# Graph attention on one core: the Q rows move ahead of the sums in each step, and GpSimd asks for two free slots at every second group

## The chip, the cores and the metric

The kernel runs on one core of a Trainium2 chip. The metric is the device time of one execution in microseconds. Before the change it is 2591.94 us, the median of 3 runs (2590.86 to 2595.94).

## What is computed

One layer of graph attention with a residual, a batch norm over nodes and a layer norm over features. There are N = 12500 nodes with D = 128 features, E = 212500 edges sorted by destination, and 8 heads of 16 features.

```python
Q, K, V = (x @ WQ), (x @ WK), (x @ WV)            # each (N, 8, 16)
Eh = (edge_attr @ WE).reshape(-1, 8, 16)
score = K[src] * Q[dst] / sqrt(16) * Eh
score = exp(clip(score.sum(-1, keepdims=True), -5.0, 5.0))
wV = segment_sum(V[src] * score, dst)
Z  = segment_sum(score, dst)
h  = x + (wV / (Z + 1e-6)).reshape(N, D)
y  = (h - h.mean(0)) * rsqrt(h.var(0) + 1e-5) * gamma + beta
out = layernorm(x + y)
```

## The kernel before, in words

The program has three stages. A projection stage makes K and V rows for all nodes and stores them to memory as `kv_rows` (one row of 256 floats for each node). An edge stage walks over the edges. A last stage does both norms and writes the result.

**The edge stage.** The edges are cut into 416 groups of 512 (4 tiles of 128; the last group has one tile). A group is one step. 16 steps make a turn, and there are 26 turns: the first and the last are written out, the 24 between them are a hardware loop. A step does this for its group n:

- GpSimd gathers the K and V rows of the 512 sources with 4 indirect DMAs (L564), into one of 16 slots of `ring`. The first 12 groups are not gathered from `kv_rows`: their x rows are gathered early, and TensorE turns (L853) and projects (L862) them in the first ten steps. That is the lift; a step u of the first turn projects group u + 2 and turns group u + 3, and between the two ScalarE copies the turned rows out (L678).
- TensorE makes the edge product `eh_ps` (L882, 8 matmul records), the Q rows `qe_ps` of the group's window of 42 nodes (L872, 4 records), and the sums of messages and scores per node of the window, `agg_ps` (L890 and L892, 8 records each).
- VectorE multiplies K by Q (L1219) and by the edge product (L1225), reduces over the head (L1228), clips (L1230), adds the sums of the group two steps back to the result (L1161, L1162), makes a one-hot of group n + 3 (L1147), and after ScalarE's exponent weighs V (L1072).

**What sets the order.** Each engine has its own list of instructions, written out by hand, and semaphores between them. TensorE's step u is: the edge product of group u + 2, then the sums of group u, then the Q rows of group u + 2. The Q rows go into the PSUM buffer (one of two) whose first columns hold the scores of group u, so they have to come after the weighing of group u. The sums wait for the kept scores (`score_kept`) and the weighed V rows (`msg_done`). The last matmul of the sums raises `agg_ready`, the last of the Q rows raises `qe_ready`, the last of the edge product raises `eh_ready`. VectorE's L1219 waits for the gather of its group and for `qe_ready`; L1225 waits for `eh_ready`; L1161 waits for `agg_ready` of the group two steps back.

GpSimd's list in this stage is nothing but gathers and, ahead of the four of a group n from 16 on, one wait: `agg_ready` of group n - 16, after which that slot is free. Three kinds of extra work ride along in a turn on TensorE: the projection of later Q rows at step 1 (L765), the turning of score sums at step 7 (L900), and of their reciprocals at step 12 (L907).

Of the kernel before, what the change touches and what calls it, by code (L numbers as in the profile page):

```python
# [7 lines left out]
SLOTS = 16  # L8
# [23 lines left out]
def build(nc, x, xT, src, dst, dst_rows, first, first_tiles, edgeT, wq, wk, wv, we, gamma, beta, out):  # L32
# [33 lines left out]
    with ExitStack() as ctx:  # L66
# [6 lines left out]
        def sem(name):  # L73
            return ctx.enter_context(nc.semaphore(name))
# [160 lines left out]
        msg_done = sem("msg_done")  # L235
        agg_ready = sem("agg_ready")
# [64 lines left out]
        def group(t, u, k=0):  # L301

            return t + (u + k) // SLOTS, (u + k) % SLOTS, t * SLOTS + u + k
# [5 lines left out]
        def raw_of(g, j):  # L309

            room = room_of(g)
            if room >= KVB:
                return kv[:, room, j, 0:D]
            return more_raw[:, g, j * D:(j + 1) * D] if g < MORE else raw[:, g - MORE, j * D:(j + 1) * D]
# [191 lines left out]
        @block.gpsimd  # L506
        def _(pool):
            nc.gpsimd.memset(ident[:, :], 0.0).then_inc(ident_zero, 1)
            nc.gpsimd.memset(zeros, 0.0).then_inc(zeros_made, 1)
            pool.wait_ge(ident_zero, 1)  # L510
            nc.gpsimd.affine_select(out=ident[:, :], in_=ident[:, :], compare_op=ALU.not_equal, fill=1.0, base=0,
                                    pattern=[[-1, P]], channel_multiplier=1).then_inc(consts_made, 1)
            nc.gpsimd.iota(iota_i[:, :], pattern=[[1, HALF]], base=0, channel_multiplier=0).then_inc(consts_made, 1)
            nc.gpsimd.iota(steps_i, pattern=[[-PARTS, WIN]], base=-PARTS, channel_multiplier=1).then_inc(consts_made, 1)
            nc.gpsimd.iota(tile_i.rearrange("p (i w) -> p i w", w=TURNS), pattern=[[1, TP], [-SLOTS * TILES, TURNS]], base=-SLOTS * TILES, channel_multiplier=TP).then_inc(consts_made, 1)
            nc.gpsimd.iota(base_i, pattern=[[BLK, TURNS + 1], [0, SLOTS]], base=-BLK, channel_multiplier=0).then_inc(consts_made, 1)

            def stray_gathers(g):
                pool.wait_ge(st_loaded, 48 * (g + 1))
                pool.wait_ge(st_bounded, g + 1)  # L520
                pool.sem_inc(st_gathering, 1)
                for j in range(TILES):
                    for rows, ends, to in ((kv_rows, st_src, st_kv), (x, st_safe, st_x)):
                        pool.indirect_dma_start(
                            out=to[:, j, :], out_offset=None, in_=rows,
                            in_offset=bass.IndirectOffsetOnAxis(ap=ends[:, j:j + 1], axis=0),
                        ).then_inc(st_gathered, 16)

            def lift(g, landed):
                for j in range(TILES):  # L530
                    pool.indirect_dma_start(
                        out=raw_of(g, j), out_offset=None, in_=x,
                        in_offset=bass.IndirectOffsetOnAxis(ap=src_t[:, g * TILES + j:g * TILES + j + 1], axis=0),
                    ).then_inc(landed, 16)

            def strays_over():
                pool.wait_ge(st_begun, NG + 1)
                pool.wait_ge(st_stored, 16)
                for g in range(LIFT):
                    lift(g, st_gathered)  # L540

            pool.wait_ge(idx_landed[0], 16)
            for g in range(LIFT):
                if g >= 2:
                    pool.wait_ge(proj_high, PACE[g - 2])
                if room_of(g) == SLOTS - 2:
                    pool.wait_ge(setup_step, 5)
                lift(g, kv_landed[room_of(g)])
            pool.wait_ge(rel_made, 1)
            nc.gpsimd.memset(z_live[0:HEADS, :], 0.0).then_inc(z_moved, 1)  # L550

            for s in range(KVB):
                pool.wait_ge(kv_stored[s], stores_into(s))

            def gather(n):
                s = room_of(n % SLOTS)
                if n == LIFT:
                    pool.wait_ge(idx_landed[1], 16)
                if n == LIFT + SOON:
                    pool.wait_ge(idx_landed[2], 16)  # L560
                if n >= SLOTS:
                    pool.wait_ge(agg_ready, n - SLOTS + 1)
                for j in range(tiles_of(n)):
                    pool.indirect_dma_start(  # L564
                        out=kv[:, s, j, :], out_offset=None, in_=kv_rows,
                        in_offset=bass.IndirectOffsetOnAxis(ap=src_t[:, n * TILES + j:n * TILES + j + 1], axis=0),
                    ).then_inc(kv_landed[s], 16)

            for n in range(LIFT, LIFT + HEAD):
                gather(n)  # L570
            strays(pool, lambda: None, stray_gathers, strays_over)
            for n in range(LIFT + HEAD, NG):
                gather(n)

            for k in range(TURNS):
                size = size_of(k)
                for u in range(k * BLK // PIECE, (k * BLK + size - 1) // PIECE + 1):
                    pool.wait_ge(late_landed[u], 16)
                pool.wait_ge(y1_done, k + 1)
                if k >= 4:  # L580
                    pool.wait_ge(yT_ready, k - 3)
                by_tile = y_sum[:, k % 4, 0:size].rearrange("d (j p) -> d p j", j=TILES)
                cut = min(max(LIFT * PIECE - k * BLK, 0), size)
                for lo, hi in ((0, cut), (cut, size)):
                    if lo < hi:
                        y_in, x_in = (a.rearrange("d (p j) -> d p j", j=TILES) for a in (y_one[:, k % 4, lo:hi], late(k * BLK + lo, k * BLK + hi)))
                        op = nc.gpsimd.tensor_tensor(by_tile[:, lo // TILES:hi // TILES, :], y_in, x_in, ALU.add)  # L587
                op.then_inc(y_done, 1)
# [170 lines left out]
        def _(pe):  # L759
# [107 lines left out]
            def spread_q(t, u, k):  # L867
                turn, s, n = group(t, u, k)
                pe.wait_ge(win_landed[s % EARS], 16 * twice(turn, s))
                pe.wait_ge(ohT_made, n + 1)  # L870
                for j in range(tiles_of(n)):
                    last = pe.matmul(qe_ps[s % 2][:, j * P:(j + 1) * P], ohT[:, s % 4, j * P:(j + 1) * P], q_win[:, s % EARS, :], start=True, stop=True)  # L872
                last.then_inc(qe_ready, 1)
# [11 lines left out]
            def sum_range(t, u):  # L885
                _, s, n = group(t, u)
                pe.wait_ge(score_kept, n + 1)
                pe.wait_ge(msg_done, n + 1)
                for j in range(tiles_of(n)):
                    pe.matmul(msg_ps[s % 2], kv[:, room_of(s), j, D:KV], onehot[:, s % 8, j, :], start=(j == 0), stop=(j == tiles_of(n) - 1))  # L890
                for j in range(tiles_of(n)):
                    last = pe.matmul(z_ps[s % 2], score[:, s % 4, j * HEADS:(j + 1) * HEADS], onehot[:, s % 8, j, :], start=(j == 0), stop=(j == tiles_of(n) - 1))  # L892
                last.then_inc(agg_ready, 1)
# [16 lines left out]
            def edge_turn(t):  # L910
                turn = t if isinstance(t, int) else None
                left = SLOTS if turn == TURNS - 1 else 2 * SLOTS
                for u in range(SLOTS):
                    if u == 1 and turn not in (0, TURNS - 1):
                        pe.wait_ge(xq_landed, 16 * t)
                        project_q(aux_ps, xq, BLK)
                    if turn != 0:
                        if u == 7:
                            turn_z(t, t * SLOTS + LAG, QP)
                        if u == 12:  # L920
                            turn_back(t, QP)
                    if u + 2 < left:
                        edge_product(t, u, 2)
                    if turn == 0 and u + AHEAD < LIFT:
                        late_project(u + AHEAD)
                    sum_range(t, u)
                    if u + 2 < left:
                        spread_q(t, u, 2)
                    if turn == 0 and u + 1 + AHEAD < LIFT:
                        late_turn(u + 1 + AHEAD)  # L930
                    if turn == TURNS - 1 and u in IDLE:
                        keep_on(IDLE[u])
# [429 lines left out]
```

## Time and profile before

| | before |
|---|---|
| median of 3 runs | 2591.94 us |
| the profiled execution | 2592.89 us |
| its span, first to last instruction | 2591.0 us |
| busy: TensorE matmul, weight load | 2017.2, 1821.7 us |
| busy: VectorE, ScalarE, GpSimd | 1649.4, 808.3, 1617.6 us |
| mean granted TensorE clock | 0.632 |
| gathers of L564 | 1613, mean 950 ns |

The profiled execution is 0.95 us over the median. No engine is busy all the time. Busy time of a matmul is modelled at its end (a matmul's record has a measured start only), so a record of TensorE tells when a matmul was taken up and not when its result was known to others. "remote" as the end of a wait means that no record was found that ended it.

### The profile page before, as it was taken

The numbers are of one execution on the slowest core, as the hardware profiler recorded it, in microseconds if no ns is written. First come the engines' busy times: TensorE is split into PE (matmuls) and PEld (weight loads), VectorE is DVE, ScalarE is ACT, GpSimd is POOL, SyncE is SP. The second block draws the span as 40 slices with busy tenths as digits, with TensorE's granted clock in tenths as the row PEclk, the third lists the DMA queues.
The fourth block names the chain that finished last, engine by engine and source line by source line (L and its number), as shares of the span: only waits on it lengthen the run. The fifth ranks groups of instructions, "written<-read, shape, count | busy, mean of one in ns | idle before, by whom it ended". The sixth has DMA issues, their size and how long they took to land.

```text
span 2591.0 us, 43649 instructions
## 1 busy us (share of the span) xinstructions
PE 2017.2 (78%) x12749; PEld 1821.7 (70%) x12749; DVE 1649.4 (64%) x3732; ACT 808.3 (31%) x1876; POOL 1617.6 (62%) x1700
## 2 busy tenths in 40 slices
PE   8678778778778787777777777788877877787886
PEld 7567667667677677777677766677767776677775
DVE  5466666666666666666666666666666666666687
ACT  2343323323323323223233333332332332332335
POOL 7566666666666666666666666666666666666614
PEclk9785666566656566566666666655665656656577
DMA  9655555555555555555555555555555545555553
GB/s 340 224 167 164 170 171 179 159 168 184 165 164 177 166 163 176 171 163 167 175 172 175 164 172 169 164 170 175 168 161 176 180 148 180 170 176 161 172 201 105
DMA packets 190769, 451.68 MB, mean 174 GB/s; under 512 B 91454, under 2 KB 98958, under 8 KB 176656
## 3 DMA queue, kind: packets, MB, share of 16 engines
q1 hardware_dynamic: 111648, 235.56, 27.6%
q0 software_dynamic: 78960, 214.67, 27.0%
q14 instruction: 145, 1.19, 0.1%
q8 instruction: 16, 0.26, 0.0%
HBM read 420.10 MB, written 29.98 MB: 174 GB/s over the span
## 4 chain that ended last, share of the span: by engine, by line
PE 37%; DVE 29%; issue 18%; another core or an unknown queue 12%; DVEq 3%; DMA 0%; ACT 0%; SPq 0%; POOL 0%; POOLq 0%; ACTq 0%
PE eh_ps L882 11%; PE agg_ps L890 11%; DVE kq L1225 7%; DVE ssum L1228 6%; PE qe_ps L872 5%; DVE ring L1072 5%; PE agg_ps L892 4%; DVE kq L1219 4%; DVEq L1151 2%; DVE onehot L1147 2%; PE aux_ps L900 1%; DVE acc L1161 1%; DVE z_live L1162 1%; PE aux_ps L765 1%
## 5 line engine op out<-in xcount | busy, mean ns | idle before, releaser
L564 POOL DMA_INDIRECT ring<-kv_rows,src_t x1613 | 1532.5, 950 | 872.8 <-issue 417.7
L882 PE MATMUL eh_ps<-we_sb,ea 128*128 128x128 f32 x3322 | 790.0, 402 | 271.5 <-issue 192.1
L882 PEld LDWEIGHTS eh_ps<-we_sb,ea 128*128 128x128 f32 x3322 | 684.1, 298 | 327.3 <-issue 239.5
L890 PEld LDWEIGHTS agg_ps<-onehot,ring 128*128 128x128 f32 x3322 | 650.6, 286 | 206.5 <-issue 194.5
L890 PE MATMUL agg_ps<-onehot,ring 128*128 128x42 f32 x3322 | 652.9, 362 | 160.0 <-issue 102.4
L1219 DVE TENSOR_TENSOR kq<-ring,qe_ps 128x512 f32<-128x512 f32 x416 | 285.0, 685 | 742.5 <-remote 509.6
L648 ACT ACTIVATE qe_ps<-sclip 128x32 f32<-128x32 f32 x416 | 83.7, 201 | 1644.7 <-DVE sclip L1230 883.4
L1225 DVE TENSOR_TENSOR kq<-kq,eh_ps 128x512 f32<-128x512 f32 x416 | 285.8, 687 | 57.3 <-DVE kq L1219 9.2
L642 ACT ACTIVATE ohT<-ohT,ones 126x512 bf16<-126x512 bf16 x416 | 300.1, 721 | 13.5
L640 ACT ACTIVATE ohT<-rel_wide,minus_w 126x512 bf16<-126x512 bf16 x416 | 295.1, 709 | 0.1
L1228 DVE TENSOR_REDUCE ssum<-kq 128x32 f32<-128x512 f32 x416 | 285.0, 685 | 14.3
L1072 DVE TENSOR_TENSOR ring<-ring,qe_ps 128x512 f32<-128x512 f32 x416 | 281.3, 676 | 3.0 <-ACT qe_ps L648 2.9
L872 PE MATMUL qe_ps<-q_win,ohT 126*128 126x128 bf16 x1661 | 232.4, 278 | 63.2 <-issue 62.9
L892 PE MATMUL agg_ps<-onehot,score 128*8 128x42 f32 x3322 | 268.4, 246 | 5.9 <-issue 5.1
L892 PEld LDWEIGHTS agg_ps<-onehot,score 128*8 128x8 f32 x3322 | 188.3, 111 | 35.7 <-issue 6.0
L872 PEld LDWEIGHTS qe_ps<-q_win,ohT 126*128 126x128 bf16 x1661 | 127.9, 118 | 112.2 <-issue 64.9
L1147 DVE TENSOR_TENSOR onehot<-agg_ps,rel_t 128x168 f32<-128x168 f32 x416 | 137.7, 331 | 2.8
L1161 DVE TENSOR_TENSOR acc<-acc,agg_ps 128x42 f32 x416 | 83.3, 200 | 18.9 <-issue 17.4
L1230 DVE TENSOR_SCALAR sclip<-ssum 128x32 f32<-128x32 f32 x416 | 85.1, 205 | 14.5
L651 ACT ACTIVATE score<-sclip 128x32 f32<-128x32 f32 x416 | 88.5, 213 | 0.0
L1162 DVE TENSOR_TENSOR z_live<-z_live,agg_ps 8x42 f32 x416 | 77.6, 187 | 2.6
L587 POOL TENSOR_TENSOR ea<-ea,ring 128x480 f32<-128x480 f32 (+2 forms) x27 | 30.9, 1180 | 70.4 <-ACT ea L731 68.3
(159 smaller groups left out, 869.1 us busy)
## 6 DMA issues: line engine op xcount, KB each, us to landing
ea<-in_edgeT SPq DMA_DIRECT2D x104, 1024.0 KB
rel_wide<-rel_rows SPq DMA_DIRECT2D x104, 512.0 KB
ring<-kv_rows,src_t POOLq DMA_INDIRECT x1613
q_win<-q_rows SPq DMA_DIRECT2D x416, 31.5 KB
kv_rows<-ring SPq DMA_DIRECT2D x24, 512.0 KB
q_rows<-q_st SPq DMA_DIRECT2D x27, 360.0 KB
ring<-in_xT SPq DMA_DIRECT2D x12, 512.0 KB, 5.8
xs<-in_xT SPq DMA_DIRECT2D x25, 240.0 KB
```

Of the source, the lines that this page charges most:

```text
L564: pool.indirect_dma_start(out=kv[:, s, j, :], out_offset=None, in_=kv_rows, in_offset=bass.IndirectOffsetOnAxis(ap=src_t[:, n * TILES + j: ...
L640: nc.scalar.activation(ohT[:, s % 4, :], rel_wide[0:ROWS, half, s % QUAD * EG:(s % QUAD + 1) * EG], ACT.Square, bias=minus_w[0:ROWS, :]).t ...
L642: nc.scalar.activation(ohT[:, s % 4, :], ohT[:, s % 4, :], ACT.Relu, scale=-1.0, bias=ones[0:ROWS, :]).then_inc(ohT_made, 1)
L872: last = pe.matmul(qe_ps[s % 2][:, j * P:(j + 1) * P], ohT[:, s % 4, j * P:(j + 1) * P], q_win[:, s % EARS, :], start=True, stop=True)
L882: last = pe.matmul(eh_ps[s % 2][:, j * P:(j + 1) * P], ea[:, s % EARS, j * P:(j + 1) * P], we_sb[:, :], start=True, stop=True)
L890: pe.matmul(msg_ps[s % 2], kv[:, room_of(s), j, D:KV], onehot[:, s % 8, j, :], start=(j == 0), stop=(j == tiles_of(n) - 1))
L892: last = pe.matmul(z_ps[s % 2], score[:, s % 4, j * HEADS:(j + 1) * HEADS], onehot[:, s % 8, j, :], start=(j == 0), stop=(j == tiles_of(n) ...
L1072: nc.vector.tensor_tensor(v, v, wide, ALU.mult).then_inc(done, 1)
L1147: nc.vector.tensor_tensor(onehot[:, s % 8], places, rel, ALU.is_equal).then_inc(onehot_done, 1)
L1219: nc.vector.tensor_tensor(rows, kv[:, room, 0:tiles, 0:D], qe, ALU.mult).then_inc(kq_done, 1)
L1225: nc.vector.tensor_tensor(rows, rows, eh, ALU.mult).then_inc(prod_done, 1)
L1228: nc.vector.tensor_reduce(ssum[:, 0:sums], rows.rearrange("p j (h d) -> p (j h) d", d=DH), AX.X, ALU.add).then_inc(ssum_done, 1)
```

## The change

Two edits. On TensorE the Q rows of group u + 2 are put ahead of the sums of group u; the wait for the weighed V rows of group u, which both need, moves with them to the front, and the sums keep their wait for the scores. On GpSimd only every second group waits, and it waits for `agg_ready` of two groups, its own slot's and the next one's.

```diff
@@ gather(n), GpSimd
-                if n >= SLOTS:
-                    pool.wait_ge(agg_ready, n - SLOTS + 1)
+                if n >= SLOTS and n % 2 == 0:
+                    pool.wait_ge(agg_ready, n - SLOTS + 2)
@@ sum_range(t, u), TensorE
                 pe.wait_ge(score_kept, n + 1)
-                pe.wait_ge(msg_done, n + 1)
@@ edge_turn(t), TensorE
-                    sum_range(t, u)
+                    pe.wait_ge(msg_done, group(t, u)[2] + 1)
                     if u + 2 < left:
                         spread_q(t, u, 2)
+                    sum_range(t, u)
```

On TensorE, at the end of the first turn, one step before (the edge product of the group two ahead in `eh_ps1`, the sums of this group in `agg_ps1`, the Q rows of the group two ahead in `qe_ps1`):

```order
L882 MATMUL eh_ps1<-we_sb,ea 128x128 [waits prod_done]
L882 MATMUL eh_ps1<-we_sb,ea 128x128 x3
L890 MATMUL agg_ps1<-onehot,ring 128x42 [waits msg_done,score_kept]
L890 MATMUL agg_ps1<-onehot,ring 128x42 x3
L892 MATMUL agg_ps1<-onehot,score 8x42 x4
L872 MATMUL qe_ps1<-q_win,ohT 128x128 [waits ohT_made,win_landed1]
L872 MATMUL qe_ps1<-q_win,ohT 128x128 x3
```

and the same step now (the lines of the sums have become L889 and L891):

```order
L882 MATMUL eh_ps1<-we_sb,ea 128x128 [waits prod_done]
L882 MATMUL eh_ps1<-we_sb,ea 128x128 x3
L872 MATMUL qe_ps1<-q_win,ohT 128x128 [waits ohT_made,win_landed1,msg_done]
L872 MATMUL qe_ps1<-q_win,ohT 128x128 x3
L889 MATMUL agg_ps1<-onehot,ring 128x42 [waits score_kept]
L889 MATMUL agg_ps1<-onehot,ring 128x42 x3
L891 MATMUL agg_ps1<-onehot,score 8x42 x4
```

The Q rows have moved past eight matmuls (sixteen records) of sums, and the sums are the last of the step.

On GpSimd, the first groups that are gathered from `kv_rows` (three groups without a wait, then those that wait for a slot), before:

```order
L295 UNCONDITIONAL_BRANCH
L564 DMA ring<-kv_rows,src_t 128x256 x12
L564 DMA ring<-kv_rows,src_t 128x256 [waits agg_ready]
L564 DMA ring<-kv_rows,src_t 128x256 x3
L564 DMA ring<-kv_rows,src_t 128x256 [waits agg_ready]
```

and now:

```order
L295 UNCONDITIONAL_BRANCH
L564 DMA ring<-kv_rows,src_t 128x256 x12
L564 DMA ring<-kv_rows,src_t 128x256 [waits agg_ready]
L564 DMA ring<-kv_rows,src_t 128x256 x7
L564 DMA ring<-kv_rows,src_t 128x256 [waits agg_ready]
```

Eight gathers now follow one wait, where it was four.

## Rows read from the trace of the kernel before

**Rows 1.** The page, part 1: busy us, share of the span, instructions.
```profile
PE 2017.2 (78%) x12749; PEld 1821.7 (70%) x12749; DVE 1649.4 (64%) x3732; ACT 808.3 (31%) x1876; POOL 1617.6 (62%) x1700
```

**Rows 2.** Who waited for whom, GpSimd: us in total, times, longest us.
```profile
POOL ring L564 <- remote: 410.9, 223, 2.3
...
POOL ring L564 <- PE agg_ps L892: 39.6, 20, 11.8
```

**Rows 3.** Busy time by stretch: us, PE, PEld, DVE, ACT, POOL, clock, DMA, GB/s.
```profile
171.00:2475.00 2304.00, 1801.31 (x11360) 1630.50 (x11359) 1463.90 (x3323) 694.87 (x1650) 1475.20 (x1553) 0.60 0.54 170
```

**Rows 4.** Timeline, GpSimd, 1299 to 1323: start, us, instruction, idle before.
```profile
1299.32 0.94 POOL L564 DMA_INDIRECT ring<-kv_rows,src_t  x1 [1.23 <-remote]
...
1311.25 0.94 POOL L564 DMA_INDIRECT ring<-kv_rows,src_t  x1 [2.23 <-remote]
...
1322.99 0.94 POOL L564 DMA_INDIRECT ring<-kv_rows,src_t  x1 [2.05 <-remote]
```

**Rows 5.** Timeline, VectorE, the same stretch.
```profile
1314.84 0.69 DVE L1219 TENSOR_TENSOR kq<-ring,qe_ps 128x512 f32<-128x512 f32 x1
...
1317.82 0.68 DVE L1072 TENSOR_TENSOR ring<-ring,qe_ps 128x512 f32<-128x512 f32 x1
1322.89 0.69 DVE L1219 TENSOR_TENSOR kq<-ring,qe_ps 128x512 f32<-128x512 f32 x1 [4.39 <-remote]
```

**Rows 6.** Timeline, TensorE matmuls, the same stretch.
```profile
1316.38 1.77 PE L890 MATMUL agg_ps<-onehot,ring 128*128 128x42 f32 x8
1318.09 0.73 PE L892 MATMUL agg_ps<-onehot,score 128*8 128x42 f32 x8
1318.74 0.61 PE L872 MATMUL qe_ps<-q_win,ohT 126*128 126x128 bf16 x4
...
1321.56 0.49 PE L890 MATMUL agg_ps<-onehot,ring 128*128 128x42 f32 x2
1322.58 1.30 PE L890 MATMUL agg_ps<-onehot,ring 128*128 128x42 f32 x6 [0.53 <-issue]
```

**Rows 7.** Timeline, GpSimd, the first and the last gathers from `kv_rows`.
```profile
79.83 0.95 POOL L564 DMA_INDIRECT ring<-kv_rows,src_t  x1 [4.50 <-DMA kv_rows<-ring]
...
111.37 0.95 POOL L564 DMA_INDIRECT ring<-kv_rows,src_t  x1 [11.84 <-PE agg_ps L892]
...
117.39 0.94 POOL L564 DMA_INDIRECT ring<-kv_rows,src_t  x1 [1.32 <-PE agg_ps L892]
...
123.45 0.94 POOL L564 DMA_INDIRECT ring<-kv_rows,src_t  x1 [1.36 <-remote]
...
2474.65 0.94 POOL L564 DMA_INDIRECT ring<-kv_rows,src_t  x1 [2.17 <-remote]
```

**Rows 8.** Timeline, VectorE, its first step and two steps of the tail.
```profile
102.53 0.69 DVE L1219 TENSOR_TENSOR kq<-ring,qe_ps 128x512 f32<-128x512 f32 x1 [13.38 <-remote]
...
2499.55 0.67 DVE L1219 TENSOR_TENSOR kq<-ring,qe_ps 128x512 f32<-128x512 f32 x1
...
2503.03 0.67 DVE L1219 TENSOR_TENSOR kq<-ring,qe_ps 128x512 f32<-128x512 f32 x1
```

**Rows 9.** Timeline, TensorE, the first steps, with the lift.
```profile
93.23 0.58 PE L872 MATMUL qe_ps<-q_win,ohT 126*128 126x128 bf16 x4 [1.93 <-issue]
...
113.09 1.03 PE L862 MATMUL aux_ps<-w_kv,z_wide 128*128 128x256 f32 x4
113.96 1.03 PE L862 MATMUL spare_ps<-w_kv,z_wide 128*128 128x256 f32 x4
114.82 0.98 PE L890 MATMUL agg_ps<-onehot,ring 128*128 128x42 f32 x8
115.73 0.47 PE L892 MATMUL agg_ps<-onehot,score 128*8 128x42 f32 x8
116.14 0.40 PE L872 MATMUL qe_ps<-q_win,ohT 126*128 126x128 bf16 x4
```

**Rows 10.** Timeline, ScalarE, the copy between turning and projecting in the lift.
```profile
117.27 0.58 ACT L678 COPY xs<-spare_ps 128x512 f32<-128x512 f32 x1 [1.15 <-PE spare_ps L853]
```

## The prediction

> **What bounds the kernel now.** I read the page's busy shares first. No engine is full: TensorE's matmuls take 78% of the span, VectorE 64%, GpSimd 62% [rows 1]. So some chain of waits sets the time, and the question is whose. The waits of GpSimd answer it [rows 2]: 223 waits of 410.9 us ended by something of which no record was found, and 20 of 39.6 us ended by the sums. GpSimd's list here is nothing but gathers and the wait for a free slot, so all 243 are waits for a slot. Its busy time by stretch gives the pace [rows 3]: 1553 gathers in the 2304 us between 171 and 2475, that is 1.4835 us a gather, 5.934 us a group of four and 11.87 us for two groups.
>
> The timeline shows the pattern [rows 4]. GpSimd issues eight gathers, one each 1.25 us, then stands still for 2.05 to 2.23 us, and issues eight again: from 1299.32 to 1311.25 (11.93) and to 1322.99 (11.74). It ran on after its fourth gather because the next group's slot was then already free.
>
> Next, what the others do in such a stretch. VectorE starts a multiplication by Q at 1314.84 and the next one only at 1322.89, after 4.39 us of idle time [rows 5]. The Q rows that it needs were taken up by TensorE at 1318.74 for 0.61, so they were ready by about 1319.4 [rows 6]. VectorE learnt of it 3.5 us later, at the moment at which GpSimd too was let go (1322.99). **TensorE's signals came late, and bunched, and they came when GpSimd's stretch was over**: 11.64 us after its first gather. At the start of the stage it is the same with a longer stretch: GpSimd begins at 79.83 a run of 16 gathers [rows 7], Q rows are taken up at 93.23 [rows 9], and VectorE starts at 102.53 [rows 8], 22.70 after the run's first gather. Both are 1.42 to 1.45 us for each gather. I take this as the working rule: while GpSimd issues a run, most of TensorE's signals reach nobody; they arrive some 2 us after its last gather. TensorE itself goes on: behind the Q rows of 1318.74 it took up an edge product and two matmuls of the next sums (1321.56), stood 0.53, and went on at 1322.58 [rows 6].
>
> So the loop is: GpSimd issues a run, the signals come out, GpSimd finds a free slot and starts again. VectorE has two steps to do per run. In the tail, where no gather is left, a step takes 3.48 us (2499.55 to 2503.03, rows 8), so two take 7.0 and fit into 11.87. VectorE and TensorE have room; the gathers' run and its 2 us do not.
>
> **The change part by part.** The sum is made against the profiled execution, 2592.89 us, which is 0.95 over the median.
>
> *TensorE, Q rows ahead of the sums.* Nothing is added: per step the same 4 matmul records of Q rows and 8 of sums. The Q rows are taken up earlier by what stood between, 1316.38 to 1318.74, 2.36 us, and the sums later by the Q rows' 0.61 [rows 6]. Neither end of that is paid by the one who waits: the Q rows' signal was already 3.5 us early against VectorE's start, so 2.36 more are worth 0. The wait for the weighed V rows moves to the front, and behind it now wait the Q rows and the sums, both of which needed it already. The sums get 0.61 later in a stretch where they too wait for the release: 0, if they are out by then (the rival below says what if not). No queue of SP or GpSimd is passed.
>
> *GpSimd, one wait for two slots.* 200 waits in place of one for each of 400 groups; the removed wait instructions cost nothing that shows (0.30 us between gathers stays in the 1.25). All runs become eight gathers. Today they are eights and fours: 243 waits over 400 groups make 157 eights and 86 fours. The second slot's sums are one step later than the first's. If both are in the same bunch, the wait for the second costs nearly nothing. The cost of a pair is then a row's: 11.93 or 11.74, against the mean of 11.87. I take 11.93, as the pair's start now hangs on the last signal of the bunch: 194 pairs in 2304 us (2304 / 11.87), each +0.06, **+12 us**. The ends: 11.74 each time gives 194 x -0.13 = **-25**; two fours after one another, 117.39 to 123.45 [rows 7], are 6.06 each, 12.12 a pair, 194 x 0.25 gives **+48**. I take 11.93 because it is an eight, as all will be, and the nearer to the mean of the two.
>
> *The start.* Today the first waiting run begins at 111.37, on the sums of group 0. Now it needs the sums of group 1, taken up at 114.82 and 115.73 for 0.47, so out at 116.20, and with two handovers of 0.1 seen at 116.4 [rows 9]: **+5**. It then issues eight in one go while the lift is still under way. In the lift a step has a chain that a plain step lacks: ScalarE's copy of the turned rows 0.58 [rows 10], the projection 113.09 to 114.99, the sums from there to 116.20 (1.21) and the Q rows' 0.40 [rows 9], together 4.1, and four handovers of 0.1 (as between the starts of VectorE and GpSimd at the release, rows 4 and 5) make it about 4.5 us. Today fours alternate with it at a period of 6.0 to 6.06 [rows 7], and the chain's parts get through between them. With an eight, if the turned rows' signal is stuck until the run is over, the chain comes behind it: 11.6 + 4.5 = 16.1 for two steps, in place of 12.06. The 8 steps from 2 to 9 make 4 such pairs, 4 x 4.0 = **+16**. Ends: 0, if the turned rows get out early in the run; +24, if a pair pays the 4.5 and 1.5 more for a second copy and its projection's head.
>
> *The tail.* The last run begins at 2474.65 today, and what stands behind it is the consumers' way to the end. Starting a run one sum later lets the consumers be a step further when it begins; of a step's 3.48 us [rows 8] I take **-3**, with ends 0 and -6 (two halves of a pair, 5.9).
>
> Sum: +12 + 5 + 16 - 3 = +30, 2623 in the profiled execution, and less 0.95 **2622 us**. With all ends: -25 + 5 + 0 - 6 = -26 (2566) to 48 + 5 + 24 = +77 (2669).
>
> A rule that bears on GpSimd's idle time: the rows show the same gap of 2.05 to 2.23 us ahead of run after run, and VectorE let go in the same instant as GpSimd [rows 4, 5]. The Trainium skill, Perfetto Trace Analysis, section Optimization Strategy, says that one gap repeating on the engine that should be full can mean too few buffers for the next tile. By it the 2 us would be a want of slots, and to ask for two would make each run wait for a further sum, the price of the third rival below; by the rows, where two engines with different waits start together, the gap belongs to the run itself and asking for two is nearly free. My sum follows the rows.
>
> **The rivals.**
>
> *Faster: the chain of the lift gets through, and eights run at the shorter period.* Place: the turned rows (L853) at steps 2 to 9, and the release in the steady stretch. For it: some signals do pass inside a run (VectorE's start at 1314.84 lies 3.6 us after GpSimd's start at 1311.25, rows 4 and 5), the Q rows are now out 2.36 earlier and may be one of these, and the fours, the worst shape, vanish. Against it: 8 gathers hold twice as long as 4. Price: -25 + 5 + 0 - 3 = -23, **2569 us**. It decides if the turned rows' signal is out before the run's last gather, and the slots' signals come with the first of the bunch.
>
> *No change to be measured.* The steady pairs keep 11.87 and the lift's cost is one pair's 4 us: 0 + 5 + 4 - 3 = +6, or with pairs at 11.84 zero: **2592 us**, within 0.2% (5.2 us, about what a measurement of this kernel can tell from none).
>
> *Much slower: the second sum is not yet in TensorE's hands when the run ends.* TensorE stalled at 1322.58 after two of the next sums' matmuls [rows 6], so what it can take up behind a held signal is limited, and the sums are now last in the step. If a step's added work (the turn's extra matmuls at steps 1, 7 and 12) pushes the second sums past that limit, the pair pays a sum's 2.36 us and the handover, 2.5: for 3 steps in each of 24 turns 72 x 2.5 = +180, **2772 us**; for every pair 194 x 2.5 = +485, 3077. Against it: the six matmuls that were left took 1.30, within GpSimd's own 2.05 us.
>
> *Much faster: GpSimd no longer stops.* If both sums are known before its eighth gather, a run is followed at once by the next, and the most that could vanish is 2.2 us a pair; the slots' signals would have to pass in the run, which few do. At a fifth of it, 194 x 0.45 = -87, **2505 us**.
>
> That the change does not do what it says is no rival: the order of instructions shows both edits as described.
>
> **How the numbers follow.** The forecast (slower by 0.2% to 3%, its own range 2597 to 2669) gets 0.46: fours must go and a pair needs the later signal, which the rows show plainly; the lift's price is the least certain. Much slower 0.12, faster 0.23, much faster 0.04, no change 0.15. So faster 0.27, same 0.15, slower 0.58. The range leaves out the two far rivals (0.16) and reaches from the faster rival's lower end to the forecast's upper one, 2564 to 2666.
>
> **What would show it.** GpSimd's waits: 200 instead of 243, each run eight gathers, with 2.1 to 2.3 us before it. The first waiting gather at about 116, not 111.37. The stretch from 171 on: 1.49 us a gather or a little more (1.483 now). Pairs of the lift 16 us apart. VectorE's multiplication by Q still starting when GpSimd does. Wrong would be: a wait of GpSimd over 3 us in the steady stretch (the second sums are late, third rival), VectorE's starts coming well before GpSimd's (the Q rows got out, and the move is worth something), or runs of the lift at 12 us.

## The result

The changed kernel takes 2613.51 us (median of 8 runs, 2612.72 to 2616.94), the kernel before 2592.84 in the same 8 rounds: ratio 1.0083, interval 1.0072 to 1.0094. Forecast were 2622 and "slower". The profiled execution after has a span of 2613.2 us, against 2591.0.

The waits of GpSimd after the change (us in total, times, longest us), which answer to [rows 2]:

```profile
POOL ring L564 <- remote: 402.2, 185, 2.6
POOL ring L564 <- PE agg_ps L891: 72.9, 15, 17.1
```

200 waits in place of 243, as the edit says, yet 475.1 us in place of 450.5. The growth lies in the waits that name the sums, 39.6 to 72.9 us, and the longest has grown from 11.8 to 17.1. GpSimd's timeline tells when they fall (start, us, instruction, idle before); it answers to [rows 7]:

```profile
79.34 0.95 POOL L564 DMA_INDIRECT ring<-kv_rows,src_t  x1 [3.90 <-DMA kv_rows<-ring]
...
116.10 0.95 POOL L564 DMA_INDIRECT ring<-kv_rows,src_t  x1 [17.08 <-PE agg_ps L891]
...
134.06 0.94 POOL L564 DMA_INDIRECT ring<-kv_rows,src_t  x1 [8.26 <-PE agg_ps L891]
...
151.59 0.94 POOL L564 DMA_INDIRECT ring<-kv_rows,src_t  x1 [7.84 <-PE agg_ps L891]
...
187.73 0.94 POOL L564 DMA_INDIRECT ring<-kv_rows,src_t  x1 [9.12 <-PE agg_ps L891]
...
2503.93 0.94 POOL L564 DMA_INDIRECT ring<-kv_rows,src_t  x1 [2.16 <-remote]
```

Between 116.10 and 187.73 there are four runs of eight gathers. The kernel before needs for the same 32 gathers 111.37 [rows 7] to this row of its timeline:

```profile
159.44 0.94 POOL L564 DMA_INDIRECT ring<-kv_rows,src_t  x1 [1.32 <-remote]
```

So the 22.2 us between the two spans split by GpSimd's rows as follows:

- the first gather comes 0.5 us sooner (79.34 against 79.83);
- from there to the first waiting run: 36.76 against 31.54, **+5.2**;
- the four pairs of the lift: 71.63 against 48.07, **+23.6**;
- the next 1560 gathers, up to the last run: 2316.20 (187.73 to 2503.93) against 2315.21 (159.44 to 2474.65), **+1.0**; a pair takes 11.878 us, and before 11.872 by the same count from 171.45 on;
- from the last run to the end: 109.3 against 116.4, **-7.1**.

The steady stretch, 89% of the span, has hardly moved. Most of the loss, 23.6 us, lies in the 70 us of the lift, 5.2 us lie ahead of it, and 7.1 us come back at the end.

### The profile page after: what moved, and what is told of

Read it like the earlier page. It is cut to its first block, busy times and chain, and to the rows that moved or that the text cites. A ratio compares the mean times of both kernels' runs of the same rounds, so it can differ in the third digit from the quotient of the medians.

```text
span 2613.2 us, 43595 instructions
## 1 busy us (share of the span) xinstructions
PE 2092.5 (80%) x12749; PEld 1898.2 (73%) x12749; DVE 1641.2 (63%) x3732; ACT 808.6 (31%) x1876; POOL 1610.3 (62%) x1700
## 4 chain that ended last, share of the span: by engine, by line
PE 50%; DVE 20%; issue 17%; another core or an unknown queue 10%; DVEq 2%; ACT 1%; DMA 0%; POOL 0%; SPq 0%; ACTq 0%; POOLq 0%
PE eh_ps L882 18%; PE agg_ps L889 14%; PE agg_ps L891 6%; PE qe_ps L872 5%; DVE kq L1225 4%; DVE ssum L1228 4%; DVE kq L1219 3%; DVE ring L1072 3%; PE aux_ps L765 2%; DVEq L1151 2%; DVE onehot L1147 1%; PE aux_ps L899 1%; DVE acc L1161 1%; DVE z_live L1162 1%
## 5 line engine op out<-in xcount | busy, mean ns | idle before, releaser
L882 PE MATMUL eh_ps<-we_sb,ea 128*128 128x128 f32 x3322 | 841.2, 412 | 297.7 <-issue 265.1
L882 PEld LDWEIGHTS eh_ps<-we_sb,ea 128*128 128x128 f32 x3322 | 699.4, 300 | 376.4 <-issue 310.3
L889 PE MATMUL agg_ps<-onehot,ring 128*128 128x42 f32 x3322 | 687.1, 377 | 30.2 <-issue 30.1
L889 PEld LDWEIGHTS agg_ps<-onehot,ring 128*128 128x128 f32 x3322 | 666.2, 295 | 40.9 <-issue 40.9
L872 PE MATMUL qe_ps<-q_win,ohT 126*128 126x128 bf16 x1661 | 255.9, 296 | 90.3 <-issue 59.7
L891 PE MATMUL agg_ps<-onehot,score 128*8 128x42 f32 x3322 | 278.2, 250 | 35.4 <-issue 35.3
L872 PEld LDWEIGHTS qe_ps<-q_win,ohT 126*128 126x128 bf16 x1661 | 191.7, 140 | 143.9 <-issue 86.4
L891 PEld LDWEIGHTS agg_ps<-onehot,score 128*8 128x8 f32 x3322 | 193.6, 113 | 62.5 <-issue 32.0
L1230 DVE TENSOR_SCALAR sclip<-ssum 128x32 f32<-128x32 f32 x416 | 99.6, 239 | 14.5
```

Source lines behind the costliest of these rows:

```text
L882: last = pe.matmul(eh_ps[s % 2][:, j * P:(j + 1) * P], ea[:, s % EARS, j * P:(j + 1) * P], we_sb[:, :], start=True, stop=True)
```

## What a run of eight does to the lift

Theory after the result: in the lift each step needs TensorE's turned rows to reach ScalarE, and a run of eight gathers keeps that signal back until it is over. The timeline of the changed kernel, one lift pair, ScalarE and TensorE:

```profile
120.88 0.66 PE L853 MATMUL spare_ps<-ident,ring 128*128 128x128 f32 x4
121.62 1.16 PE L882 MATMUL eh_ps<-we_sb,ea 128*128 128x128 f32 x8
127.58 0.58 ACT L678 COPY z_wide<-spare_ps 128x512 f32<-128x512 f32 x1 [7.00 <-remote]
128.06 0.21 ACT L648 ACTIVATE qe_ps<-sclip 128x32 f32<-128x32 f32 x1
128.21 2.07 PE L862 MATMUL aux_ps<-w_kv,z_wide 128*128 128x256 f32 x4 [5.44 <-ACT z_wide L678]
130.08 1.91 PE L862 MATMUL spare_ps<-w_kv,z_wide 128*128 128x256 f32 x4
131.78 0.63 PE L872 MATMUL qe_ps<-q_win,ohT 126*128 126x128 bf16 x4
132.21 1.18 PE L889 MATMUL agg_ps<-onehot,ring 128*128 128x42 f32 x8
133.32 0.47 PE L891 MATMUL agg_ps<-onehot,score 128*8 128x42 f32 x8
```

The rows were turned by 121.54 (120.88 and 0.66). ScalarE stood 7.00 us and copied them at 127.58, that is 11.48 after the run's first gather at 116.10. The trace also keeps the times at which semaphores were raised, and the one that tells of these turned rows was raised at 127.55, 6.0 us after the end of their record: it is the signal that came late, not ScalarE. Only then come the projection, the Q rows and the sums, whose end at 133.79 lets GpSimd go at 134.06: 6.2 us of chain behind the release, where the forecast had 4.5. The projection alone is 1.7 us longer than the forecast's. The same execution by stretch (us, then busy time with instructions of PE, PEld, DVE, ACT, POOL; clock, DMA share, GB/s):

```profile
119.30:122.80 3.50, 3.39 (x33) 2.84 (x31) 3.14 (x8) 1.25 (x2) 2.59 (x4) 1.00 0.38 112
122.80:128.20 5.40, 0.00 (x0) 0.00 (x0) 0.26 (x2) 0.62 (x3) 2.39 (x3) 0.76 0.30 93
128.20:131.80 3.60, 3.59 (x9) 2.68 (x10) 0.69 (x1) 1.65 (x5) 0.00 (x0) 0.50 0.02 5
131.80:134.20 2.40, 2.40 (x25) 2.25 (x24) 2.03 (x4) 0.48 (x1) 0.14 (x1) 0.86 0.61 196
```

TensorE was granted its full 2.4 GHz before it fell idle for 5.4 us, and half of that, 1.2 GHz, while it projected: from the projection's start to that of the Q rows 3.57 us (128.21 to 131.78), where the kernel before took 1.73 (113.09 to 114.82, rows 9) with a clock of 1.00. The Trainium skill, TensorE: Matmul & The Clock Gate, section HAM oscillation — how this bites in real kernels, says that a wait between bursts can throttle the engine so that the next burst starts cold; these rows agree.

## Which edit, and where

**TensorE's edit alone** (GpSimd as before):

```diff
-                if n >= SLOTS and n % 2 == 0:
-                    pool.wait_ge(agg_ready, n - SLOTS + 2)
+                if n >= SLOTS:
+                    pool.wait_ge(agg_ready, n - SLOTS + 1)
```

> Only TensorE's edit: the Q rows stand ahead of the sums, GpSimd waits for one slot at each group as before. Theory (the lift is paid by GpSimd's runs of eight, and the steady stretch by GpSimd's own 1.48 us a gather, so the Q rows' place is worth nothing there): ratio to the kernel before 0.998 to 1.002, the runs of the lift still fours 6.0 to 6.6 us apart (the Q rows' 0.6 now stand ahead of the sums that GpSimd waits for), 1.48 us a gather in the steady stretch. Rival (the later sums cost by themselves): ratio 1.004 or more, with GpSimd's wait ahead of a run longer by 0.6 us. Second rival (the earlier Q rows pay, and the pair wait costs more than the 22 us that showed): ratio 0.996 or less.

Measured: 2591.47 us, ratio 0.9995 (0.9986 to 1.0004). Runs of the lift 5.9 to 6.1 us apart, 11.876 us for eight gathers from 172 on. By itself the move of the Q rows is worth nothing, as the theory has it.

**GpSimd's edit alone** (TensorE's order as before):

```diff
-                if n >= SLOTS:
-                    pool.wait_ge(agg_ready, n - SLOTS + 1)
+                if n >= SLOTS and n % 2 == 0:
+                    pool.wait_ge(agg_ready, n - SLOTS + 2)
```

> Only GpSimd's edit: runs of eight gathers, one wait for two slots; TensorE's order is the old one. Theory (the runs of eight hold back the turned rows of the lift): pairs of the lift some 17 us apart, a little less than the 17.3 to 18.8 of the changed kernel because the sums that GpSimd waits for stand ahead of the Q rows; steady pairs 11.87; ratio to the kernel before 1.005 to 1.010. Rival (the two edits make the cost together): ratio under 1.004 and pairs of the lift under 14 us.

Measured: 2646.26 us, ratio 1.0207 (1.0193 to 1.0221). Pairs of the lift 17.1 to 17.6 us, as expected, but the ratio is more than twice the upper end. The miss is in the steady stretch: 12.016 us a pair in place of 11.878, over 195 pairs 27 us. So the two edits do not add: alone the one costs 53 us and the other nothing, together they cost 21. The Q rows' place buys back over 30 us of what the pair wait costs. (Besides the 27 us, the four pairs of the lift take 69.28 us against 48.07 before, and the first waiting run is 4.5 us later behind the first gather.)

Where the 27 us come from stands in the waits by place in the turn. GpSimd's mean wait ahead of groups 6 and 0 of a turn is 2.83 and 2.49 us (24 of each), against 2.28 and 2.25 in the changed kernel; the other six differ by 0.16 or less. 24 times 0.55 and 0.24 make 19 of the 27 us; the rest is spread too thin to attribute. The pair at 6 waits for the sums of step 7, where score sums are turned (L900, now L899), the pair at 0 for those of step 1, where later Q rows are projected. One such run with the pair wait and the old order, GpSimd, TensorE and VectorE:

```profile
1410.89 0.94 POOL L564 DMA_INDIRECT ring<-kv_rows,src_t  x1 [2.12 <-PE agg_ps L892]
...
1419.65 0.95 POOL L564 DMA_INDIRECT ring<-kv_rows,src_t  x1 [0.31 <-issue]
1420.89 1.77 PE L890 MATMUL agg_ps<-onehot,ring 128*128 128x42 f32 x8
1422.38 0.69 DVE L1219 TENSOR_TENSOR kq<-ring,qe_ps 128x512 f32<-128x512 f32 x1 [3.71 <-remote]
1422.59 0.73 PE L892 MATMUL agg_ps<-onehot,score 128*8 128x42 f32 x8
1423.59 0.95 POOL L564 DMA_INDIRECT ring<-kv_rows,src_t  x1 [2.99 <-PE agg_ps L892]
```

and the run of the same groups in the changed kernel:

```profile
1399.26 0.95 POOL L564 DMA_INDIRECT ring<-kv_rows,src_t  x1 [2.13 <-remote]
...
1405.30 1.88 PE L889 MATMUL agg_ps<-onehot,ring 128*128 128x42 f32 x8
1407.11 0.73 PE L891 MATMUL agg_ps<-onehot,score 128*8 128x42 f32 x8
...
1408.02 0.94 POOL L564 DMA_INDIRECT ring<-kv_rows,src_t  x1 [0.30 <-issue]
...
1410.84 0.69 DVE L1219 TENSOR_TENSOR kq<-ring,qe_ps 128x512 f32<-128x512 f32 x1 [4.31 <-remote]
1411.17 0.94 POOL L564 DMA_INDIRECT ring<-kv_rows,src_t  x1 [2.21 <-remote]
```

In the old order the second sums are still running when the release comes (VectorE is let go at 1422.38, they end at 1423.32), so GpSimd waits 2.99. With the Q rows first, these sums ended at 1407.84, before GpSimd's eighth gather began: VectorE is one step further at the same point of a run, since its Q rows no longer stand behind sums, and the sums that GpSimd needs are those of an earlier step of VectorE's. GpSimd then pays its own 2.21 and no more.

**Pair wait in the steady stretch only, in the old order and in the new.** GpSimd's lines are the same in both; the cut shows them against the changed kernel.

```diff
+                if n >= SLOTS and n < 28:
+                    pool.wait_ge(agg_ready, n - SLOTS + 1)
-                if n >= SLOTS and n % 2 == 0:
+                elif n >= SLOTS and n % 2 == 0:
                     pool.wait_ge(agg_ready, n - SLOTS + 2)
```

> GpSimd waits for pairs from group 28 on (one slot at a time in the lift), TensorE in the old order (sums ahead of the Q rows). Tells whether the steady cost of the pair wait in the old order, 12.02 us a pair against 11.88 with the Q rows first, stands without the lift's loss. Theory (in the old order the second sums of a pair are taken up only about when GpSimd's last gather ends or after it, at two pairs of a turn later than its own 2 us): 12.00 to 12.05 a pair, ratio to the kernel before 1.008 to 1.013. Rival (in the old order the steady cost came from the lead lost in the lift): 11.90 or less a pair, ratio 1.003 or less.

Measured, old order: 2621.11 us, ratio 1.0094 (1.0079 to 1.0110), 12.04 us a pair from group 28 on (the profiled execution lies 6.5 us over the median). The steady cost stands without the lift.

> Both edits, but up to group 27 GpSimd waits for one slot at each group, as before; pairs only from group 28 on. Theory (all of the loss lies in the lift, the steady stretch keeps 11.87 to 11.88 a pair, the end is 7 us shorter): the 28.8 us of the lift vanish, 2585 us in place of 2613.5, ratio to the kernel before 0.996 to 1.000. Rival (the consumers' lead that the fours of the lift keep is given back in the steady stretch, so that the pair wait costs anyway): ratio 1.004 or more, with steady pairs of 11.95 or more.

Measured, Q rows first: 2587.05 us, ratio 0.9979 (0.9970 to 0.9988), 11.881 us a pair. The lift's loss is gone, and this version is a little faster than both kernels. Its gain is at the end: 112.0 us from the last run on, against 116.4 before.

**One slot less, at every group.** Is it the later sum that costs, or the length of the run?

```diff
-                if n >= SLOTS and n % 2 == 0:
+                if n >= SLOTS:
                     pool.wait_ge(agg_ready, n - SLOTS + 2)
```

> Q rows first, and GpSimd waits at every group, but for the sums of one group later than its slot needs (a lead of 15 groups in place of 16): runs may stay fours, though each needs the later sum. Tells the length of a run from the lateness of the sum. Theory (it is the length of the run that costs in the lift): the first waiting run at 116 as in the changed kernel, then fours 6.0 to 6.6 apart in the lift, steady 1.48 us a gather; ratio to the kernel before 0.998 to 1.004. Rival (it is the later sum): the lift costs 25 us or more as in the changed kernel, ratio 1.007 or more.

Measured: 2592.29 us, ratio 0.9997 (0.9988 to 1.0006). The first waiting run is at 116.27, as in the changed kernel, and after it come fours 6.0 us apart:

```profile
116.27 0.94 POOL L564 DMA_INDIRECT ring<-kv_rows,src_t  x1 [17.20 <-PE agg_ps L891]
...
122.32 0.94 POOL L564 DMA_INDIRECT ring<-kv_rows,src_t  x1 [1.36 <-PE agg_ps L891]
...
128.30 0.94 POOL L564 DMA_INDIRECT ring<-kv_rows,src_t  x1 [1.29 <-remote]
```

Each group now waits for the later sum, and nothing is lost: it is the length of the run. It also bears on the rule that the prediction cited from the Trainium skill (Perfetto Trace Analysis, Optimization Strategy): with a lead of 15 groups in place of 16 eight gathers still take 11.87 us, so this case does not bear out a want of slots behind the repeating gap.

## What a run does to TensorE's signals

**Runs of sixteen:**

```diff
+                if n >= SLOTS and n < 28:
+                    pool.wait_ge(agg_ready, n - SLOTS + 1)
-                if n >= SLOTS and n % 2 == 0:
-                    pool.wait_ge(agg_ready, n - SLOTS + 2)
+                elif n >= SLOTS and n % 4 == 0:
+                    pool.wait_ge(agg_ready, n - SLOTS + 4)
```

> Q rows first, one slot at a time in the lift, then GpSimd waits for four slots at every fourth group: runs of sixteen. Doubles what the change did to the run. Theory (a run holds TensorE's signals for 1.42 us a gather, 22.7 for sixteen, in which the others can finish about two of the four steps): the fourth sums are 5 to 9 us late at each run, 28 to 32 us for sixteen gathers in place of 23.75, ratio 1.15 to 1.30. Rival (GpSimd's own 1.48 us a gather is all that counts, whatever the run): ratio 0.99 to 1.02.

Measured: 3187.19 us, ratio 1.2284 (1.2262 to 1.2307). Two successive runs of GpSimd:

```profile
1723.42 0.95 POOL L566 DMA_INDIRECT ring<-kv_rows,src_t  x1 [8.22 <-PE agg_ps L893]
...
1752.44 0.94 POOL L566 DMA_INDIRECT ring<-kv_rows,src_t  x1 [9.28 <-PE agg_ps L893]
```

The mean is 30.0 us for sixteen gathers, with 8 to 13 us of waiting. That is the prediction's third rival in full: two steps fit into a run, four do not. TensorE and VectorE in the first of these runs:

```profile
1727.04 0.39 PE L874 MATMUL qe_ps<-q_win,ohT 126*128 126x128 bf16 x4
...
1736.91 0.23 PE L891 MATMUL agg_ps<-onehot,ring 128*128 128x42 f32 x1 [0.92 <-issue]
...
1740.52 0.69 DVE L1221 TENSOR_TENSOR kq<-ring,qe_ps 128x512 f32<-128x512 f32 x1 [8.78 <-remote]
...
1746.06 0.68 PE L891 MATMUL agg_ps<-onehot,ring 128*128 128x42 f32 x3 [2.60 <-issue]
```

In a run this long TensorE does not simply go on, as the prediction's working rule has it. From 1730 to 1746 it takes up its matmuls in ones, twos and threes, with 0.3 to 2.6 us ahead of them in which no recorded wait holds it. Its gaps of over 0.25 us add up to 11.8 us for a run of sixteen, against 2.2 for a run of eight in the changed kernel. So the 3187 us hold a stalled TensorE as well as late signals, and these runs do not tell which brings the other. Nor is every signal kept to the end: the Q rows that end at 1727.43 reach VectorE 13.1 us later, at 1740.52, but that is 17.1 us after the first gather, in the middle of the run.

**Three gathers a group** (on the version with pairs past the lift; every fourth gather is left out):

```diff
-                for j in range(tiles_of(n)):
+                for j in range(min(3, tiles_of(n)) if n >= SLOTS else tiles_of(n)):
                     pool.indirect_dma_start(
...
-                        dve.wait_ge(kv_landed[room], 16 * (TILES * go + tiles_of(n)))
+                        dve.wait_ge(kv_landed[room], 16 * (3 * go + (4 if tiles_of(n) == 4 else 2)))
```

> The kernel with pairs past the lift and Q rows first, which leaves out the fourth of the four gathers of every group from 16 on (VectorE and TensorE work on the old rows of that tile, so all their instructions stay). Theory (the gathers set the pace, 1.48 us each): runs of six at 8.9 us, 4.45 us a group if TensorE, busy 4.8 us a group now at its granted clock of 0.59, can follow, else up to 4.9; 2010 to 2190 us, ratio 0.78 to 0.85. Rival (a chain of waits between the other engines sets the pace and GpSimd only follows): 5.7 us a group or more, ratio over 0.96.

Measured: 2144.43 us, ratio 0.8265 (0.8250 to 0.8280). Runs of six take 9.12 us in the median and 9.60 in the mean, 4.8 us a group. With a quarter of the gathers gone, and nothing else, the group became 19% shorter. No chain between the other engines held the 5.94.

**The first run cut** (on the version with pairs past the lift):

```diff
+                if n == LIFT + 2:
+                    pool.wait_ge(qe_ready, 1)
+                if n == LIFT + 3:
+                    pool.wait_ge(agg_ready, 1)
```

> The kernel with pairs past the lift and Q rows first, and GpSimd's first run of 16 gathers cut: before group 14 it waits for the Q rows of group 0, before group 15 for the sums of group 0. Theory (TensorE's first signals are held back until the run of 16 is over, 22.7 us): VectorE's first multiplication starts at about 94 in place of 102, the sums of group 0 are known by about 100, group 16 is gathered from 105 or 106 on in place of 110; 2581 to 2584 us, ratio to the kernel before 0.995 to 0.9975. Rival (the first steps are late for another reason than the run): VectorE's first multiplication stays at 100 or later and GpSimd's 16 gathers end later, ratio 1.000 or more.

Measured: 2585.53 us, ratio 0.9967 (0.9955 to 0.9979). GpSimd, TensorE and VectorE at the start:

```profile
79.97 0.95 POOL L570 DMA_INDIRECT ring<-kv_rows,src_t  x1 [4.58 <-DMA kv_rows<-ring]
...
93.40 0.58 PE L878 MATMUL qe_ps<-q_win,ohT 126*128 126x128 bf16 x4 [2.13 <-ACT ohT L648]
94.12 0.69 DVE L1225 TENSOR_TENSOR kq<-ring,qe_ps 128x512 f32<-128x512 f32 x1 [4.90 <-PE qe_ps L878]
94.26 0.94 POOL L570 DMA_INDIRECT ring<-kv_rows,src_t  x1 [4.61 <-PE qe_ps L878]
...
100.92 0.94 POOL L570 DMA_INDIRECT ring<-kv_rows,src_t  x1 [1.97 <-PE agg_ps L897]
...
105.91 0.95 POOL L570 DMA_INDIRECT ring<-kv_rows,src_t  x1 [0.30 <-issue]
```

While GpSimd stands, TensorE's signal takes no time that shows: the Q rows of 93.40 end at 93.98, VectorE starts at 94.12. Before, in a run, those of 93.23 reached VectorE at 102.53 [rows 8, 9]. Group 16 is gathered from 105.91 on, against 110.08 without the cut. The ratio is in the expected range, the time 1.5 us over it. Of the versions that gather everything this has the lowest ratio, about 9 us or 0.33% under the kernel before, but its interval overlaps that of the version without the cut.

## A theory that fell: the list of the lift

In the changed kernel's lift the second step's exponent stood in ScalarE's list behind the copy (clip ended at 122.56, exponent at 128.06), and its sums in TensorE's list behind the projection. So I took the chain out of the way:

```diff
@@ TensorE, step u
-                    if turn == 0 and u + AHEAD < LIFT:
-                        late_project(u + AHEAD)
...
                     sum_range(t, u)
+                    if turn == 0 and u + AHEAD < LIFT:
+                        late_project(u + AHEAD)
@@ ScalarE, step u
                     exponent(t, u)
+                    if turn == 0 and 0 < u and u + AHEAD < LIFT:
+                        late_copy(u + AHEAD)
...
-                    if turn == 0 and u + 1 + AHEAD < LIFT:
-                        late_copy(u + 1 + AHEAD)
```

> The changed kernel with the lift's chain taken out from in front of the sums: ScalarE makes the exponent of a step before it copies the turned rows, TensorE projects them after the sums. Same work, runs of eight everywhere. Theory (what cost the lift 17.3 to 18.8 us a pair is that the second step's exponent stood in ScalarE's list behind the copy, and its sums in TensorE's behind the projection, while the turned rows' signal was held by the run): pairs of the lift 12 to 15 us, 10 to 25 us off the changed kernel's time, ratio to the kernel before 0.999 to 1.005. Rival (in the lift the run holds back the Q rows and edge product alike, whatever stands ahead of the sums): pairs of the lift 17 us or more, ratio 1.007 or more.

> The kernel with its first run cut and pairs past the lift, with the same two moves in the lift (exponent ahead of the copy, projection after the sums). Theory (single slots in the lift already run at GpSimd's pace of fours, 6.0 us a group, so there is nothing to win there but the step in which an eight still stood, the third): lift fours 6.0, 0 to 3 us less than without the moves, ratio 0.9955 to 0.9975. Rival (the lift's later projection makes VectorE's steps late): ratio 0.999 or more.

These two runs were made on a chip on which the kernel before took 2626.78 us, so only ratios and the lift's periods are read. Measured: the changed kernel with the moves 1.0130 (1.0114 to 1.0145), pairs of the lift 16.6 to 19.2 us; the version with the cut 1.0051 (1.0037 to 1.0065), its lift now mostly 7.9 us a step where it was 6.0. Both expectations missed, and the rivals held. The timeline of the first shows why, ScalarE and VectorE in the run that began at 120.23:

```profile
125.24 0.57 ACT L678 COPY xs<-spare_ps 128x512 f32<-128x512 f32 x1
...
131.80 0.59 ACT L683 COPY ring<-aux_ps 128x512 f32<-128x512 f32 x1 [6.00 <-remote]
131.86 0.69 DVE L1201 COPY ring<-spare_ps 128x512 f32<-128x512 f32 x1 [5.80 <-remote]
```

The copy of the turned rows no longer waits (125.24, 5.0 after the run's start). Instead the projected rows' signal is the one that is kept: both engines that copy them stand 6 us and go on at 131.8, 11.57 after the run's first gather. Whichever of the chain's signals falls late into a run is held, and the step is paid behind the release. The order within the step does not help; shorter runs do.

## Why the prediction was right and where not

- *What bounds.* Right: GpSimd's run and what it holds back set the pace. Shown by the 19% for a quarter of the gathers, by the 23% for runs of sixteen, and by the signal that passes at once when GpSimd stands.
- *"Neither end of that is paid ... worth 0".* True for the move alone (0.9995), wrong beside the pair wait. There the earlier Q rows put VectorE a step ahead and keep the second sums from being late: 12.02 or 12.04 us a pair without them, 11.88 with them. This step failed. The third rival's mechanism is real in the old order, at two of the three places named for it (the turn's extra work at steps 1 and 7), but costs 0.2 to 0.6 us there, not 2.5.
- *Steady pairs, +12.* Mis-sized: +1.0. One row's 11.93 stood for all; the runs of eight scatter between 11.73 and 12.29 about 11.88, and a mean over the runs that were already eights (11.861 over 158 of them) would have been the better estimate.
- *The start, +5.* Measured +5.2.
- *The lift, +16.* The mechanism is right and the size too small: +23.6, near the upper end of 24. The chain behind the release took 6.2 us and not 4.5, as TensorE projects at half its clock after the wait that the run causes; a pair took 17.3 to 18.8 us, not 16.1.
- *The tail, -3.* Measured -7.1, past the end of -6. One step of 3.48 us was counted. The end is 114.1 us with the Q rows first alone, 115.0 with the pair wait alone, 109.3 to 112.0 with both. But it is 112.8 too with the Q rows first and one slot less, where no group waits as a pair, so the later sum seems to be enough beside the Q rows; why it is over a step was not settled.

The terms' errors partly cancel: +30 forecast, +22 in the profiled executions, +20.7 in the medians. That the total came so close is luck in part: the lift was put 8 us too low, the steady stretch 11 us too high and the end 4 us too high. The range, 2564 to 2666, lies 2 to 3 us under the ends that the sum itself gives, 2566 and 2669; the measured time is far from either.

## What to carry to other kernels

Where one engine's run of work delays the signals of others, its length is a price by itself: let it issue in pieces no longer than what the waiting engines can do meanwhile, and shortest where a chain goes back and forth between engines in each step. Two edits that each look like nothing, or like a loss, are costed together: which step's result is waited for changes with the order of the other engine. A wait that is made coarser should be tried by stretch, since with the Q rows first it was free over nine tenths of this kernel and cost 28.8 us in and before the lift.

## What was not expected of the hardware

While GpSimd issues indirect gathers, most of TensorE's signals that fall due later in the run reach VectorE, ScalarE and GpSimd only when it is over, in proportion to its length: 11.5 to 11.6 us after the first of eight gathers, 22.7 after the first of sixteen, and within 0.15 us when GpSimd stands. Signals that fall into the first few microseconds of a run can pass (the copy that went ahead 5.0 us into one had rows that were done 3.2 us into it; Q rows that were done 4.0 us into a run of sixteen did not pass), and in the runs of sixteen some come out in the middle. The release is neither the end of GpSimd's records nor that of the transfers: in the first run of the kernel before, the record of the last gather ends at 99.54 and the DMA engines move nothing from 101.50 to 102.50 (a share of 0.00), and only at 102.53 [rows 8] does VectorE start. What holds the signals was not found by these runs; the gathers' number sets how long.
